# VectorE adds the input to each of the first four mixes right behind its product

**Profiler page.** One profiled execution on the slowest core, in us unless ns is written; L12 is line 12 of the kernel. 1 busy time (PEld: TensorE's weight loads), 2 busy tenths in 40 slices (PEclk: granted clock), 3 DMA queues, 4 the chain that ended last, 5 costly groups with the idle time before them and its releaser, 6 DMA issues.

```text
span 862.1 us, 26947 instructions
## 1 busy us (share of the span) xinstructions
PE 775.8 (90%) x8470; PEld 568.3 (66%) x8471; DVE 533.6 (62%) x1714; ACT 481.6 (56%) x1249; POOL 545.1 (63%) x677
## 2 busy tenths in 40 slices
PE   4688999999999999999987849999999999999994
PEld 1345556555665566565555528999999999989741
DVE  2446778787777777777775434555555555555356
ACT  2354666666656665666663423656665666556446
POOL 5445578878887888788786660545555554545544
PEclk9988899999999999999999769999999999999998
DMA  5000112111120112112111712222222222221094
GB/s 167 13 27 17 27 54 61 61 31 57 55 66 23 59 54 67 36 46 57 52 36 33 262 47 62 79 74 63 68 65 65 67 64 62 66 57 43 17 400 183
DMA packets 48268, 61.29 MB, mean 71 GB/s; under 512 B 8594, under 2 KB 33432, under 8 KB 48048
## 3 DMA queue, kind: packets, MB, share of 16 engines
q1 hardware_dynamic: 39200, 42.76, 16.8%
q0 software_dynamic: 8704, 17.06, 5.9%
q10 hardware_dynamic: 272, 0.26, 0.1%
HBM read 37.67 MB, written 23.43 MB: 71 GB/s over the span
## 4 chain that ended last, share of the span: by engine, by line
PE 69%; POOL 10%; issue 9%; DVE 4%; ACT 3%; another core or an unknown queue 2%; DMA 2%; SPq 1%; DVEq 1%; POOLq 0%; ACTq 0%
PE psB L615 14%; PE psO L627 14%; PE psO L549 6%; PE psP L338 5%; POOL w_ring L980 4%; PE psB L491 3%; POOL dispatched_rows L1000 3%; PE psB L449 3%; PE psP L329 2%; PE psP L413 2%; PE psB L481 2%; PE psP L604 2%; PE psP L419 2%; PE psO L556 2%
## 5 line engine op out<-in xcount | busy, mean ns | idle before, releaser
L1023 POOL DMA_INDIRECT expert_results<-yw_all,row_tail x144 | 147.7, 1026 | 153.7 <-ACT yw_all L895 120.0
L885 ACT ACTIVATE hide<-psB,w_ring 128x128 f32<-128x128 f32 x432 | 126.8, 366 | 85.5 <-DVE hide L1354 48.8
L1000 POOL DMA_INDIRECT dispatched_rows<-rows,slot x128 | 130.8, 1022 | 35.1 <-issue 31.0
L615 PE MATMUL psB<-x1T,w_ring 128*128 128x128 f32 x1152 | 142.5, 277 | 6.2 <-issue 5.3
L627 PE MATMUL psO<-w_sb,hide 128*128 x1152 | 142.4, 277 | 0.6 <-ACT hide L885 0.4
L615 PEld LDWEIGHTS psB<-x1T,w_ring 128*128 128x128 f32 x1152 | 134.2, 192 | 10.0 <-issue 9.5
L627 PEld LDWEIGHTS psO<-w_sb,hide 128*128 128x128 f32 x1152 | 134.2, 192 | 1.2 <-issue 1.0
L980 POOL TENSOR_TENSOR w_ring<-w_ring,tot 128x128 f32<-128x128 f32 (+2 forms) x160 | 118.0, 759 | 0.0
L1344 DVE COPY w_ring<-w_sb 128x516 f32 x144 | 56.7, 436 | 80.6 <-issue 80.6
L1075 DVE SCALAR_TENSOR_TENSOR psP<-psP,cols,delta 128x512 f32<-128x512 f32 x80 | 57.4, 753 | 70.4 <-PE psP L338 70.4
L844 ACT ACTIVATE hide<-psO,cols 128x512 f32<-128x512 f32 x64 | 44.1, 689 | 64.0 <-PE psO L549 46.4
(11 more groups left out here) (199 smaller groups left out, 1346.9 us busy)
## 6 DMA issues: line engine op xcount, KB each, us to landing
rows<-dispatched_rows SPq DMA_DIRECT2D x144, 66.0 KB
w_sb<-expert_results SPq DMA_DIRECT2D x5, 1024.0 KB, 11.3
h_res<-in_hidden SPq DMA_DIRECT2D x16, 256.0 KB
out<-w_sb SPq DMA_DIRECT2D x16, 256.0 KB, 3.6
hT<-in_hidden_t SPq DMA_DIRECT2D x15, 256.0 KB, 4.0
w_sb<-in_w SPq DMA_DIRECT2D x14, 256.0 KB
expert_results<-yw_all,row_tail POOLq DMA_INDIRECT x144
w_sb<-in_w SPq DMA_DIRECT2D x2, 1032.0 KB
```

The lines of the kernel that those rows point to most:

```text
L615: last = mm(up_ps(p)[:, c // 2, at:at + PART], w1b[w][s][:, c * 128:(c + 1) * 128], xTe[p][:, s * PART:(s + 1) * PART], start=True, stop=True)
L885: last = A(hide[p][:, c, s * PART:(s + 1) * PART], psB[:, 2 * p + c // 2, at:at + PART], ACT.Relu, bias=w1b[w][s][:, HIDDEN + c:HIDDEN + c ...
L1000: G.indirect_dma_start(rows_dram[:, :], bass.IndirectOffsetOnAxis(slot[u % 2][:, j, k:k + 1], 0), rows[k][u % 2][:, j, :], None).then_inc( ...
L1023: G.indirect_dma_start(back_dram[:, :], bass.IndirectOffsetOnAxis(row_tail[:, i, s, 1:2].bitcast(u32), 0), yw[i][:, s, :], None, bounds_ch ...
```

**Old kernel.**

- time, median of 3 runs: 866.48 us (863.21 to 867.47)
- time of the profiled execution: 863.98 us
- its span: 862.1 us
- granted TensorE clock, mean: 0.963
- TensorE (PE) busy: 775.8 us, 90%
- VectorE (DVE) busy: 533.6 us, 62%
- ScalarE (ACT) busy: 481.6 us, 56%
- GpSimd (POOL) busy: 545.1 us, 63%

**Task.**

```python
shifted = jnp.pad(h, ((0, 0), (1, 0), (0, 0)))[:, :T_]
delta = shifted - h
x_lerp = h + delta * x_proj_mu
x0 = jnp.tanh(x_lerp @ xl_w1.T) @ xl_w2.T + xl_b2
x1 = jnp.tanh(x0).reshape(B_, T_, 5, R)
x2 = jnp.einsum('btnr,hnr->btnh', x1, x_out_w.reshape(H_, 5, R))
mus = x2 + x_bias
r_mu, w_mu, k_mu, v_mu, g_mu = (mus[:, :, i] for i in range(5))
r = (h + delta * r_mu) @ r_w.T
w_in = h + delta * w_mu
w = jnp.tanh(w_in @ w_w1.T) @ w_w2.T + w_b
k = (h + delta * k_mu) @ k_w.T
v = (h + delta * v_mu) @ v_w.T
g = (h + delta * g_mu) @ g_w.T
...
x = _layernorm(x + attention(x))
x = _layernorm(x + experts(x))
```

**Modification.** In each step of VectorE's list two neighbouring operations change places, once for the pair K, V and once for the pair W, R. The fifth mix, G, has its product and its sum next to each other in both kernels. Operations, waits, semaphores and tiles stay as they are.

```diff
                 at(-2, c_seen)
                 at(1, a_mul, MIX_K)
+                at(1, a_add, MIX_K)
                 at(1, a_mul, MIX_V)
-                at(1, a_add, MIX_K)
                 at(1, a_add, MIX_V)
                 at(0, b_state)
...
                 at(1, b_pair, 1)
                 at(2, a_mul, MIX_W)
+                at(2, a_add, MIX_W)
                 at(2, a_mul, MIX_R)
-                at(2, a_add, MIX_W)
                 at(2, a_add, MIX_R)
```

**Estimate beforehand.** The prediction took TensorE to bound the kernel in the pipelined part; slack there absorbs VectorE's 0.44 us per block, and the fill changes within 1 us either way, giving 866.5 us, range 863 to 870.5.

**Outcome.** Run time went up by 0.98%.

The changed kernel takes 874.27 us (870.17 to 877.98, 10 runs) where the kernel before takes 865.18 us (863.21 to 870.36, 10 runs). The ratio is 1.0098, 95% interval 1.0074 to 1.0122. That is 9 us more. The profiled execution has a span of 871.1 us against 862.1 and took 872.99 us.

A forecast was written before the change was run, and what follows sets the result against it.

The forecast's parts named there:

- The cost on VectorE: VectorE's block for two pairs of multiply and add: 3.04 us instead of 2.60, so 0.44 us longer.
- the saturated part absorbs it: Pipelined part, TensorE busy nine tenths or more: slack eats the 0.44 us delay of the second mix.
- the wait ahead of the V product: TensorE's 0.76 us wait for the K copy: the G mix matmul, moved to about 267.9 us, still leaves 1.5 us.
- just in time: TensorE's R half in the pipelined part: starts at 258.8 us, where R's mix would end at 258.7.
- the one on the first steps: Fill, six TensorE waits of 9.6 us: W and K 0.44 us sooner, R and V later, within 1 us either way.
- The rival named: Later V and R mixes not absorbed: 0.44 us in each of 16 units, 7 us, 873.5 us; slower by over 0.5%: 0.18.

**Why the prediction was wrong.**

The forecast was 866.5 us, within 863 to 870.5, no change; the kernel took 874.27 us, 1.0098 of before.

- **The cost on VectorE was right.** The two multiplies and two adds of a pair, with each add right behind its own product, were put at 3.04 us; they measured 3.08 us, against 2.60 before. The pair's first mix comes 0.4 us earlier, the second 0.5 us later.
- **That the saturated part absorbs it was right at its place.** Where TensorE is busy nearly all the time, from the seventh step on, a unit takes 27.9 us in both kernels, and the wait ahead of the V product shrinks from 0.74 to 0.53 us instead of moving. R's mix was said to be just in time; its matmuls came 0.2 us late, and a wait of 0.23 us for GpSimd behind them took that up. With the new order in units 5 to 15 alone the profiled execution lost nothing; the median was still 868.52 us, ratio 1.0040 (1.0014 to 1.0066), so it isn't free in every execution.
- **The step that failed is the one on the first steps: "within 1 us either way", because W and K come sooner and R and V later.** These don't cancel. TensorE goes through both mixes of a pair in a fixed order, so what follows them waits for the later one. At full clock a step took 0.85, 0.87 and 0.65 us longer (both orders with extra matmuls that keep TensorE busy), then 0.52 and 0.74 us in the next two: 3.6 us in five steps. The earlier mixes gave nothing back: the very first step came out 0.68 us shorter, but because equal matmuls ran at the full clock for a moment (1.13 us instead of 2.08), and with the extra matmuls it differed by 0.14 us only.
- **The clock was left out altogether, and it is the larger term.** The prediction's sum has no term for it, though the page before already shows a clock below full in the first slices. Between 36 and 108 us TensorE spent about 34 us at 1.2 GHz in the changed kernel and 20 us before. The steps from unit 2 to 3 and from 3 to 4 grew by 4.71 and 2.02 us; with the clock held at 2.4 GHz they grew by 0.87 and 0.65 us. That is 5.2 us of clock, 4.6 us net of what the first step gained by it. Together with the 3.6 us of waits it makes the 8.2 us by which the two traces differ after six steps, of 9.0 us at the end.
- **The rival named was the wrong one.** It had every one of the 16 units pay 0.44 us, which gives 873.5 us. That is close to the time by luck and not by its cause: the new order in units 0 to 4 alone took 872.78 us, ratio 1.0103, the whole loss.

The main cause: while the pipeline fills, ahead of about 150 us, TensorE waits for VectorE's mixes, and the reordering makes the second mix of each pair 0.48 us late. This costs 3.6 us directly and brings 14 us more at half clock, which cost about 5 us. TensorE's clock fell where it had been partly idle: in the kernel before it is busy 18.62 of 24 us from 36 to 60 us with a mean clock of 0.86; with extra matmuls it is busy 22.23 us and the clock stays full. This agrees with the Trainium skill, TensorE: Matmul & The Clock Gate, section What's actually happening, by which the clock is gated by how busy the array has recently been.

Open: why the new order in the saturated part, where TensorE is busy for over nine tenths, brings a longer stretch at the lower clock near 155 us in some executions (two traces show it, both with extra matmuls in the first steps; the trace of the changed kernel doesn't); and whether the longer low stretches of the first steps come from the amount of added waiting or from its moment. The two weren't tried apart.

**What to carry to other kernels.**

An independent instruction between a producer and its reader hides the wait for it; pulling each reader behind its own producer makes one result earlier and the other later by about the same, and what needs both gets only the later. Read the slack of a software pipeline separately in its fill, where no other unit's work covers a wait, and look at the granted clock there: if it already drops, a fraction of a microsecond of new waiting can cost several times itself (4.71 us in a step that loses 0.87 us at full clock). A few matmuls that nobody reads, put ahead of TensorE's waits in the fill, were worth 0.8% here.

**What the runs showed of the hardware.**

- Dependent and independent VectorE instructions of 128 x 512 differ by 0.2 us: start to start 0.88 us from a multiply to the add that reads it, 0.67 us to another multiply. A changed order with the same instructions took 3.08 us instead of 2.60.
- Extra matmuls made the kernel faster: 856.85 us instead of 864.68. From 36 to 108 us the clock was 1.00 with them and 0.86 in the mean without.
- The granted clock isn't the whole record at the start: in the kernel before the V product of 8 matmuls takes 2.08 us at 29.46 us and 1.16 us at 77.66, both under a granted clock given as 1.00; in the kernel after it takes 2.07 us at 28.59 us, under one given as 0.50. The durations of equal instructions are the safer sign of the level.
- The same kernel can have two sets of times: the new order with extra matmuls took 859.7 to 860.5 us in four runs and 866.1 to 867.4 in five, with mean clocks of 0.970 to 0.976 and 0.961 to 0.967.
